# Two sums of squares on VectorE and a shorter inverse square root in a routed layer on eight cores

## The chip, the cores and the metric

The program runs on the 8 cores of one Trainium2 chip. Each core computes its own 1024 tokens and one further output row; the cores exchange nothing. The metric is the device time in microseconds of the slowest core.

## What is computed

A residual layer over x of shape (8, 1024, 256): layer norm, then a linear attention (a decayed running sum over the sequence, an RMS norm, an output projection) and a routed feed-forward layer, both added to x.

```python
xn = layernorm(x)                              # over the 256 dimensions, eps 1e-5
# routing, for each of the 8192 tokens
scores = softmax(xn @ w_gate.T)                # 8 experts
s = scores + expert_bias                       # in 4 groups of 2
keep the 2 best groups, in them the 2 best experts; weights = scores of those
routed_in = xn[token] * weights                # sorted as a grouped product by expert
...
out = shared(xn).at[flat_idx].add(routed_out)  # routed rows land on few output rows
return x + attention(xn) + out
```

Routing needs each token's logits divided by the token's standard deviation: the logits of x less its mean, times 1/sqrt(var + eps), with var = mean(x*x) - mean(x)^2. Every core does this for all 8192 tokens, since the places of the sorted rows depend on all of them. The 7168 tokens of the other cores come in transposed, 256 dimensions as two halves of 128 partitions.

## The kernel before, in words

The order of work on each engine is written out by hand, one block per engine; semaphores tie them together. There is no scheduler. `@block.tensor`, `@block.vector`, `@block.scalar`, `@block.gpsimd` and `@block.sync` each run their list in order, so an instruction that waits holds all that stands behind it on its engine.

**The squares.** The tokens of the other cores come in seven pieces of 1024 (j = 1 to 7). ScalarE squares piece j into `sq` or `sq_b` (`squares`, L345 to L352; both halves of the dimensions in one instruction of 2048 elements per partition) and raises `sq_ready`. On TensorE `route_x(j)` multiplies a piece by the gate's weights and by a column of 1/256, `route_squares(j)` (L885) multiplies the squares by the column of 1/256. Both go through `route_products` (L850): for each half of the dimensions, four products, one per quarter of the piece, added up in one PSUM bank `l_bank`. In the profile a float32 product stands as two records, so a piece of 8 products reads x16.

**The routing.** It is done in two batches (b = 0 and 1) of 32 token tiles. ScalarE copies a batch's sums out of PSUM (`copy_logits`), TensorE transposes them (`route_transposes`), and VectorE does the rest in one long list of small instructions (L549 to L698): `route_stats(b)` forms variance and inverse deviation (a first guess from the bits of the number, then three Newton steps of three instructions each, L571 to L577), `route_scale(b)` multiplies the logits by it (L585), ScalarE takes the exponential (`router_exp`, L364), and `route_scores`, `route_groups`, `route_ranks`, `own_part`, `route_rows` and `row_parts` pick the experts by comparisons. VectorE's list interleaves them with the gate products of the shared feed-forward part (`gate_mul`). In batch 0 a memset puts 1 in the place of the inverse deviation of the core's own tokens, which are normalized already.

**The order around the change.** VectorE: gate_mul(0, 0), route_stats(0), route_scale(0), `read_mean_squares` (whose result GpSimd raises to the power -1/2, L313), gate_mul(0, 1), route_scores(0), route_groups(0), and so on to the end of batch 0, then route_stats(1), route_scale(1), both gate products of tile 1, and the rest of batch 1. ScalarE: squares(4), squares(5), router_exp(0), squares(6), squares(7), the scaling of `wo`, copy_logits(1), two silu, the row's silu, router_exp(1), a first silu for its table (L404), then `drain_o(0)` (L411). TensorE: from route_x(4) on the pieces with products of the shared part between them, transposes, the row's products, `o_part(0)`, `d_part(0)`, then `o_part(1)`, which writes the PSUM bank that drain_o(0) empties (`o_drained`), and on through `d_part` and `o_part` (both L902) to the gather of the routed rows.

SP waits for `sq_routed` 5, the fifth piece's squares, before it issues the transfer of `w2` into the first half of `sq`; nothing but that transfer and the output's stand behind it.

Of the kernel before, what the change touches and what calls it, by code (L numbers as in the profile page):

```python
# [7 lines left out]
KC = DIM // P  # L8
# [19 lines left out]
HALF = CHUNK // 2  # L28
# [6 lines left out]
OWN_PARTS = 4  # L35
OT = NT * TT // OWN_PARTS
ROW_BUFS = 4
RSQRT_GUESS = 1597463007.0

# [5 lines left out]
OWN_TILES = NT * TT  # L45


def build(nc, x_t, x_own, x_row, small, w_up, w_down, w_o, w1, w2, w3, identity, consts, out_own, out_row):
    f32, f32r, bf16, i32 = mybir.dt.float32, mybir.dt.float32r, mybir.dt.bfloat16, mybir.dt.int32
    ALU = mybir.AluOpType  # L50
    ACT = mybir.ActivationFunctionType
    AX = mybir.AxisListType
    V, G, A, T = nc.vector, nc.gpsimd, nc.scalar, nc.tensor
# [8 lines left out]
    with ctx:  # L62
# [3 lines left out]
        def sem(name):  # L66
            return ctx.enter_context(nc.semaphore(name))
# [12 lines left out]
        sq_of = [sq, sq_b, sq, sq_b]  # L80
# [147 lines left out]
        sq_ready = sem("sq_ready")  # L228
# [102 lines left out]
        def _(act):  # L331
# [32 lines left out]
            def router_exp(b):  # L364
                act.wait_ge(scaled, b + 1)
                at = slice(CT * BATCHES[b][0], CT * BATCHES[b][1])
                A.activation(prob[:, at, :], prob[:, at, :], ACT.Exp).then_inc(exp_ready, 1)
# [89 lines left out]
        def _(dve):  # L457
# [68 lines left out]

            route_at = [0] * NB

            def mark(b, ins):

                route_at[b] += 1
                ins.then_inc(route_step[b], 1)

            def after(b, back=0):
                dve.wait_ge(route_step[b], route_at[b] - back)
# [13 lines left out]
            def route_stats(b):  # L549
# [14 lines left out]
                mark(b, V.tensor_scalar(nx, x, -0.5, None, ALU.mult))  # L564
# [6 lines left out]
                for _ in range(3):  # L571
                    mark(b, V.tensor_tensor(t, y, y, ALU.mult))
                    after(b)
                    mark(b, V.tensor_tensor(t, t, nx, ALU.mult))  # L574
                    after(b)
                    mark(b, V.scalar_tensor_tensor(y, t, 1.5, y, ALU.add, ALU.mult))
                    after(b)  # L577
                if b == 0:
                    mark(b, V.memset(tok_rstd[:, 0:OWN_TILES], 1.0))
                    after(b)  # L580
# [178 lines left out]
            gate_mul(0, 1)  # L759
            route_scores(0)  # L760
            route_groups(0)
# [68 lines left out]
        def _(pe):  # L830
# [54 lines left out]
            def route_squares(j, stop=False):  # L885

                a, h = j // 2, j % 2
                pe.wait_ge(sq_ready, j)
                route_products(a, [wsq[:, :]] * KC, [sq_of[a][:, k, :] for k in range(KC)], slice(h, h + 1),
                               stop=stop).then_inc(sq_routed, 1)  # L890
# [301 lines left out]
```

## Time and profile before

| | |
|---|---|
| time, median of 3 runs | 82.11 us (81.91 to 82.2) |
| the profiled execution | 82.7 us, span 80.9 us on core 3 |
| spans of the eight cores | 79.7 to 80.9 us, granted TensorE clock 1.000 on each |
| busy, share of the span | TensorE 74.1 us (92%), VectorE 58.0 (72%), ScalarE 46.3 (57%), GpSimd 9.8 (12%) |
| chain that ended last, by engine | VectorE 40%, TensorE 36%, DMA 7%, ScalarE 5% |

The span runs from the first to the last instruction on the core; the execution's own time has some 1.8 us around it. A busy share is an average over stages: where VectorE has 72% of the span, it has no idle time at all in some stretches and much in others. The chain follows the work that ended last back through what released each step. In timelines an instruction's row carries its start, its duration, and in brackets the engine's idle time ahead of it with what ended that; a row without brackets started with no idle time. Durations of neighbours overlap a little, so that the time from start to start is what an instruction costs in an unbroken row.

### The profile page before, as it was taken

Reading aid. Unit: us, or ns where it says so; the run is one execution under the profiler, and the core shown is the slowest. Engines: PE = TensorE matmul, PEld = TensorE weight load, DVE = VectorE, ACT = ScalarE, POOL = GpSimd, SP = SyncE. Lnnn points to the kernel's source line nnn. Section 1 sums busy time; section 2 is a strip of 40 time slices with the busy share of each in tenths; the row PEclk is TensorE's granted clock in tenths of the full one; section 3 lists DMA queues with packets and bytes.
Section 4 is the critical chain, followed back from the end, with each engine's and each line's share of the span. In section 5 each row is a group of like instructions: output and inputs, shape, how many; then the busy total and the mean of one; then the engine's idle time right before and its main releaser. Section 6 shows DMA issues by size and latency. Waiting matters only on the chain.

```text
span 80.9 us, 1891 instructions; the slowest of 8 cores (79.7 to 80.9 us)
## 1 busy us (share of the span) xinstructions
PE 74.1 (92%) x742; PEld 48.3 (60%) x742; DVE 58.0 (72%) x197; ACT 46.3 (57%) x66; POOL 9.8 (12%) x30
## 2 busy tenths in 40 slices
PE   3999679999998999999999997999899999999770
PEld 3999474564444543544453885468687876655660
DVE  2066987079998198999999899999890177499710
ACT  0343470899970899992193897426525942858000
POOL 6004673100000000700000200001500000000000
PEclk9999999999999999999999999999999999999999
DMA  0899999999999999729999810000000000003730
GB/s 0 240 151 229 321 308 312 362 338 324 330 334 314 294 354 302 260 58 326 225 290 298 314 73 0 0 0 0 0 12 0 0 0 0 0 0 127 266 142 1
DMA packets 4681, 13.96 MB, mean 173 GB/s; under 512 B 568, under 2 KB 832, under 8 KB 4544
## 3 DMA queue, kind: packets, MB, share of 16 engines
q1 hardware_dynamic: 4216, 13.63, 53.2%
q10 hardware_dynamic: 456, 0.21, 1.2%
q8 instruction: 6, 0.10, 0.6%
q14 instruction: 3, 0.02, 0.1%
HBM read 12.79 MB, written 1.05 MB: 171 GB/s over the span
## 4 chain that ended last, share of the span: by engine, by line
DVE 40%; PE 36%; DMA 7%; ACT 5%; issue 4%; POOL 3%; SPq 0%; POOLq 0%; DVEq 0%
PE pair L902 12%; DMA own<-x_own 7%; DVE e_sb L486 6%; PE pair L845 6%; PE pair L1066 4%; DVE xt L519 3%; DVE own L499 2%; PE pair L1010 2%; PE pair L1052 2%; DVE own L496 2%; PE pair L1033 2%; PE pair L836 2%; DVE newton_t L574 2%; ACT L404 2%; PE pair L925 2%
## 5 line engine op out<-in xcount | busy, mean ns | idle before, releaser
L845 PE MATMUL pair<-xnt,wup 128*128 128x512 f32 x32 | 16.0, 611 | 0.0
L454 ACT ACTIVATE xt<-pair 128x1024 f32<-128x1024 f32 x8 | 8.1, 1024 | 5.0 <-PE pair L1066 5.0
L925 PE MATMUL pair<-ones 128*128 128x128 f32 x54 | 9.6, 344 | 1.3 <-DVE ones_b L703 1.3
L925 PEld LDWEIGHTS pair<-ones 128*128 128x128 f32 x54 | 8.8, 253 | 1.5 <-DVE ones_b L703 1.3
L902 PE MATMUL pair<-wo,e_sb 128*128 128x256 f32 x32 | 7.9, 386 | 0.4 <-ACT xt L411 0.4
L845 PEld LDWEIGHTS pair<-xnt,wup 128*128 128x128 f32 x32 | 5.3, 189 | 5.0 <-issue 4.9
L902 PE MATMUL pair<-wdn,xn 128*128 128x256 f32 x32 | 8.0, 389 | 0.0
L351 ACT ACTIVATE sq_b<-xt 128x2048 f32<-128x2048 f32 x4 | 7.4, 1902 | 0.0
L857 PE MATMUL pair<-xt,wgx 128*32 128x256 f32 x112 | 7.4, 382 | 0.0
L902 PEld LDWEIGHTS pair<-wo,e_sb 128*128 128x128 f32 x32 | 5.8, 190 | 1.7 <-ACT xt L411 0.8
L902 PEld LDWEIGHTS pair<-wdn,xn 128*128 128x128 f32 x32 | 5.8, 190 | 1.7 <-issue 0.8
L798 DVE CAST ws_tr_sb<-pair 128x512 fp32r<-128x512 f32 x3 | 2.1, 692 | 5.6 <-PE pair L1052 5.6
L351 ACT ACTIVATE sq<-xt 128x2048 f32<-128x2048 f32 x3 | 5.6, 1905 | 0.0
L1066 PE MATMUL pair<-a_blk,ws_tr_sb 128*128 128x512 f32 x16 | 5.6, 442 | 0.0
L857 PEld LDWEIGHTS pair<-xt,wgx 128*32 128x32 f32 x112 | 3.3, 109 | 3.4 <-issue 1.5
L1077 PE MATMUL pair<-xt,ws 128*32 128x128 f32 x128 | 4.9, 278 | 0.1
L362 ACT ACTIVATE l_sb<-pair 128x512 f32<-128x512 f32 x2 | 1.2, 597 | 5.9 <-PE pair L857 5.9
L1077 PEld LDWEIGHTS pair<-xt,ws 128*32 128x32 f32 x128 | 3.1, 109 | 2.2 <-ACT xt L454 1.3
L857 PE MATMUL pair<-sq_b,wsq 128*32 128x256 f32 x64 | 4.2, 381 | 0.0
L374 ACT ACTIVATE xn<-own,shift,rstd 128x256 f32<-128x256 f32 x4 | 2.2, 593 | 3.5 <-POOL shift L303 3.5
L411 ACT ACTIVATE xt<-pair,rms 128x256 f32<-128x256 f32 x6 | 2.5, 470 | 2.2 <-PE pair L902 2.2
L343 ACT ACTIVATE xnt<-pair 128x512 f32<-128x512 f32 x4 | 2.2, 594 | 2.8 <-PE pair L836 2.8
(179 smaller groups left out, 128.1 us busy)
## 6 DMA issues: line engine op xcount, KB each, us to landing
xt<-x_t SPq DMA_DIRECT2D x7, 1024.0 KB, 17.6
xt<-w SPq DMA_DIRECT2D x4, 512.0 KB, 7.6
own<-x_own SPq DMA_DIRECT2D x4, 256.0 KB, 6.0
sq<-w SPq DMA_DIRECT2D x1, 1024.0 KB, 12.5
out_own<-own SPq DMA_DIRECT2D x4, 256.0 KB
wup<-w_up SPq DMA_DIRECT2D x1, 512.0 KB, 8.1
wdn<-w_down SPq DMA_DIRECT2D x1, 256.0 KB, 21.4
wo<-w_o SPq DMA_DIRECT2D x1, 256.0 KB, 19.0
```

Source lines behind the costliest of these rows:

```text
L343: A.activation(xnt[:, i, k, :], tp[i][k], ACT.Copy).then_inc(xnt_ready, 1)
L351: A.activation(sq_of[a][:, :, h * HALF:h * HALF + HALF], xt[:, :, HALF * j:HALF * j + HALF], ACT.Square).then_inc(sq_ready, 1)
L411: A.activation(o_part_sb[:, n, :], o_bank[:, t * DIM:(t + 1) * DIM], ACT.Copy, scale=rms[:, at:at + 1])\
L454: A.activation(s_rows[:, n % ROW_BUFS, :], z[n % 2][:, :], ACT.Silu).then_inc(row_act_ready, 1)
L486: V.tensor_tensor_scan(e_sb[:, k, TILE * i:TILE * i + TILE], lam[:, k:k + 1].to_broadcast([P, TILE]), xnt[:, i, k, :], start, ALU.mult, AL ...
L519: V.scalar_tensor_tensor(e_sq[:, k, :], e_sb[:, k, :], c_sq[:, k:k + 1], e_sb[:, k, :], ALU.mult, ALU.mult).then_inc(esq_ready, 1)
L845: last = T.matmul(up[i][2 * m + n], wup[:, k, cols], xnt[:, i, k, :], start=(k == 0), stop=(k == KC - 1))
L857: last = T.matmul(to[:, halves, :], w[:, SLOT * slot:SLOT * slot + SLOT], groups[:, c, halves, :], start=(start and j == 0), stop=(stop an ...
L902: last = T.matmul(bank_of[:, t * DIM:(t + 1) * DIM], rows_of(t, k), w[:, k, :], start=(k == 0), stop=(k == KC - 1))
L925: T.matmul(bank[6][:, 0:P], ones[:, :], ones[:, :], start=True, stop=True)
L1066: last = T.matmul(z[n % 2][:, j * TILE:(j + 1) * TILE], ws_t[q][:, at * P:(at + 1) * P], a_blk[:, :, :].rearrange("p t h -> p (t h)"), sta ...
L1077: last = T.matmul(p_acc[SLOT * c:SLOT * c + SLOT, :], ws[:, 8 * n + j, :], s_rows[:, n % ROW_BUFS, j * HID:(j + 1) * HID], start=(n == 0 a ...
```

## The change

Two edits. First, for pieces 5 and 6 of the squares VectorE adds the two dimension halves in place (`sum_squares`), and TensorE multiplies the sum alone, with half the products; it waits for the new semaphore `sq_added`. sum_squares(5) stands ahead of route_scores(0), sum_squares(6) behind it. Second, the inverse deviation takes one step of third order (four instructions) and one Newton step (three) in place of three Newton steps, with a constant factor of 8/3 on the result that the exponential's scale of 3/8 takes out again.

```diff
+SUMMED = (5, 6)
+RSQRT_UNIT = 3.0 / 8.0
...
-                A.activation(prob[:, at, :], prob[:, at, :], ACT.Exp).then_inc(exp_ready, 1)
+                A.activation(prob[:, at, :], prob[:, at, :], ACT.Exp, scale=RSQRT_UNIT).then_inc(exp_ready, 1)
...
+            def sum_squares(j):
+
+                dve.wait_ge(sq_ready, j)
+                at = slice(HALF * (j % 2), HALF * (j % 2) + HALF)
+                s = sq_of[j // 2]
+                V.tensor_tensor(s[:, 0, at], s[:, 0, at], s[:, 1, at], ALU.add).then_inc(sq_added, 1)
...
-                mark(b, V.tensor_scalar(nx, x, -0.5, None, ALU.mult))
+                mark(b, V.tensor_scalar(nx, x, -0.5 * RSQRT_UNIT * RSQRT_UNIT, None, ALU.mult))
...
-                for _ in range(3):
-                    mark(b, V.tensor_tensor(t, y, y, ALU.mult))
-                    after(b)
-                    mark(b, V.tensor_tensor(t, t, nx, ALU.mult))
-                    after(b)
-                    mark(b, V.scalar_tensor_tensor(y, t, 1.5, y, ALU.add, ALU.mult))
-                    after(b)
+                mark(b, V.tensor_tensor(t, y, y, ALU.mult))
+                after(b)
+                mark(b, V.tensor_tensor(t, t, x, ALU.mult))
+                after(b)
+                mark(b, V.scalar_tensor_tensor(t, t, -10.0 / 3.0, t, ALU.add, ALU.mult))
+                after(b)
+                mark(b, V.scalar_tensor_tensor(y, t, 5.0, y, ALU.add, ALU.mult))
+                after(b)
+                mark(b, V.tensor_tensor(t, y, y, ALU.mult))
+                after(b)
+                mark(b, V.tensor_tensor(t, t, nx, ALU.mult))
+                after(b)
+                mark(b, V.scalar_tensor_tensor(y, t, 1.5, y, ALU.add, ALU.mult))
+                after(b)
                 if b == 0:
-                    mark(b, V.memset(tok_rstd[:, 0:OWN_TILES], 1.0))
+                    mark(b, V.memset(tok_rstd[:, 0:OWN_TILES], 1.0 / RSQRT_UNIT))
...
             gate_mul(0, 1)
+            sum_squares(5)
             route_scores(0)
+            sum_squares(6)
             route_groups(0)
...
-                pe.wait_ge(sq_ready, j)
-                route_products(a, [wsq[:, :]] * KC, [sq_of[a][:, k, :] for k in range(KC)], slice(h, h + 1),
+                halves = range(KC)
+                if j in SUMMED:
+                    pe.wait_ge(sq_added, SUMMED.index(j) + 1)
+                    halves = range(1)
+                else:
+                    pe.wait_ge(sq_ready, j)
+                route_products(a, [wsq[:, :] for _ in halves], [sq_of[a][:, k, :] for k in halves], slice(h, h + 1),
                                stop=stop).then_inc(sq_routed, 1)
```

The instructions on VectorE from gate_mul(0, 1) into route_groups(0), before and then in the change (`xn<-xn,pair` is the gate product, `gscore` the first of route_groups; the lines of the changed file are some 16 higher):

```order
L492 TENSOR_TENSOR xn<-xn,pair 128x512 [waits up_ready,silu_ready]
L592 TENSOR_REDUCE total<-prob 128x32 [waits exp_ready]
L594 TENSOR_TENSOR score<-total,par 128x256 [waits route_a]
L597 TENSOR_TENSOR score<-score,prob 128x256 [waits route_a]
L606 TENSOR_TENSOR gscore<-score 128x128 [waits route_a]
L607 RECIPROCAL total<-total 128x32
L612 TENSOR_TENSOR xt<-gscore 128x128 [waits route_a]
```

```order
L494 TENSOR_TENSOR xn<-xn,pair 128x512 [waits up_ready,silu_ready]
L534 TENSOR_TENSOR sq<-sq 128x1024 [waits sq_ready]
L608 TENSOR_REDUCE total<-prob 128x32 [waits exp_ready]
L610 TENSOR_TENSOR score<-total,par 128x256 [waits route_a]
L613 TENSOR_TENSOR score<-score,prob 128x256 [waits route_a]
L534 TENSOR_TENSOR sq_b<-sq_b 128x1024 [waits sq_ready,route_a]
L622 TENSOR_TENSOR gscore<-score 128x128
L623 RECIPROCAL total<-total 128x32
L628 TENSOR_TENSOR xt<-gscore 128x128 [waits route_a]
```

The two sums stand ahead of the first reduction and ahead of `gscore`; the second also waits for the end of route_scores. All that follows on VectorE, batch 1 too, stands behind them.

The inverse deviation of batch 0 on VectorE, before and then in the change (batch 1 has the same without the memset):

```order
L572 TENSOR_TENSOR newton_t<-tok_rstd 128x32 [waits route_a]
L574 TENSOR_TENSOR newton_t<-newton_t,half_var 128x32 [waits route_a]
L576 SCALAR_TENSOR_TENSOR tok_rstd<-newton_t,tok_rstd 128x32 [waits route_a]
L572 TENSOR_TENSOR newton_t<-tok_rstd 128x32 [waits route_a]
L574 TENSOR_TENSOR newton_t<-newton_t,half_var 128x32 [waits route_a]
L576 SCALAR_TENSOR_TENSOR tok_rstd<-newton_t,tok_rstd 128x32 [waits route_a]
L572 TENSOR_TENSOR newton_t<-tok_rstd 128x32 [waits route_a]
L574 TENSOR_TENSOR newton_t<-newton_t,half_var 128x32 [waits route_a]
L576 SCALAR_TENSOR_TENSOR tok_rstd<-newton_t,tok_rstd 128x32 [waits route_a]
L579 MEMSET tok_rstd 128x8 [waits route_a]
```

```order
L580 TENSOR_TENSOR newton_t<-tok_rstd 128x32 [waits route_a]
L582 TENSOR_TENSOR newton_t<-newton_t,var 128x32 [waits route_a]
L584 SCALAR_TENSOR_TENSOR newton_t<-newton_t 128x32 [waits route_a]
L586 SCALAR_TENSOR_TENSOR tok_rstd<-newton_t,tok_rstd 128x32 [waits route_a]
L588 TENSOR_TENSOR newton_t<-tok_rstd 128x32 [waits route_a]
L590 TENSOR_TENSOR newton_t<-newton_t,half_var 128x32 [waits route_a]
L592 SCALAR_TENSOR_TENSOR tok_rstd<-newton_t,tok_rstd 128x32 [waits route_a]
L595 MEMSET tok_rstd 128x8 [waits route_a]
```

Seven dependent instructions stand where nine stood; each waits for the one ahead of it, as before.

TensorE from piece 5 on, before and then in the change (`xt,wgx` is route_x, `sq,wsq` and `sq_b,wsq` route_squares, `xnt,wup` a product of the shared part):

```order
L857 MATMUL pair<-xt,wgx 32x256 [waits xt_in4]
L857 MATMUL pair<-xt,wgx 32x256 x7
L857 MATMUL pair<-sq,wsq 32x256 [waits sq_ready]
L857 MATMUL pair<-sq,wsq 32x256 x7
L857 MATMUL pair<-xt,wgx 32x256 [waits xt_in5]
L857 MATMUL pair<-xt,wgx 32x256 x7
L845 MATMUL pair<-xnt,wup 128x512 [waits h_ready]
L845 MATMUL pair<-xnt,wup 128x512
L857 MATMUL pair<-sq_b,wsq 32x256 [waits sq_ready]
L857 MATMUL pair<-sq_b,wsq 32x256 x7
L857 MATMUL pair<-xt,wgx 32x256 [waits xt_in6]
L857 MATMUL pair<-xt,wgx 32x256 x7
```

```order
L875 MATMUL pair<-xt,wgx 32x256 [waits xt_in4]
L875 MATMUL pair<-xt,wgx 32x256 x7
L875 MATMUL pair<-sq,wsq 32x256 [waits sq_added]
L875 MATMUL pair<-sq,wsq 32x256 x3
L875 MATMUL pair<-xt,wgx 32x256 [waits xt_in5]
L875 MATMUL pair<-xt,wgx 32x256 x7
L863 MATMUL pair<-xnt,wup 128x512 [waits h_ready]
L863 MATMUL pair<-xnt,wup 128x512
L875 MATMUL pair<-sq_b,wsq 32x256 [waits sq_added]
L875 MATMUL pair<-sq_b,wsq 32x256 x3
L875 MATMUL pair<-xt,wgx 32x256 [waits xt_in6]
L875 MATMUL pair<-xt,wgx 32x256 x7
```

The squares of pieces 5 and 6 take four products in place of eight, and wait for VectorE's sums in place of ScalarE's squares; their places in the order are the same.

## Rows read from the trace of the kernel before

**Rows 1.** The page's first line: the span of the slowest core.

```profile
span 80.9 us, 1891 instructions; the slowest of 8 cores (79.7 to 80.9 us)
```

**Rows 2.** The chain of waits, in order of time; columns are start us, us, what.

```profile
46.13 0.47 DVE prob L585
46.63 0.03 ACT prob L367
...
47.09 1.28 ACT L404
...
48.60 0.85 ACT xt L411 x2
```

**Rows 3.** The timeline of VectorE, 28 to 65 us: start us, us, engine, line, instruction, count, idle before.

```profile
28.05 0.19 DVE L556 COPY newton_t<-pair 128x32 f32<-128x32 f32 x1 [2.04 <-PE pair L895]
...
29.47 0.18 DVE L572 TENSOR_TENSOR newton_t<-tok_rstd 128x32 f32<-128x32 f32 x1
...
31.63 0.46 DVE L585 TENSOR_TENSOR prob<-prob,tok_rstd 128x288 f32<-128x288 f32 x1
...
32.08 0.68 DVE L492 TENSOR_TENSOR xn<-xn,pair 128x512 f32<-128x512 f32 x1
32.67 0.41 DVE L592 TENSOR_REDUCE total<-prob 128x32 f32<-128x256 f32 x1
...
33.58 0.42 DVE L597 TENSOR_TENSOR score<-score,prob 128x256 f32<-128x256 f32 x1
34.04 0.30 DVE L606 TENSOR_TENSOR gscore<-score 128x128 f32<-128x128 f32 x1
...
45.47 0.40 DVE L574 TENSOR_TENSOR newton_t<-newton_t,half_var 128x32 f32<-128x32 f32 x1
...
64.43 0.69 DVE L798 CAST ws_tr_sb<-pair 128x512 fp32r<-128x512 f32 x1 [3.60 <-PE pair L1052]
```

**Rows 4.** The timeline of ScalarE, 30 to 46 us.

```profile
30.86 1.28 ACT L367 ACT_TABLE_LOAD   x1
...
32.50 3.71 ACT L351 ACTIVATE sq_b<-xt 128x2048 f32<-128x2048 f32 x2
...
45.31 1.28 ACT L367 ACT_TABLE_LOAD   x1
```

**Rows 5.** The timeline of TensorE, 33 to 51 us.

```profile
33.46 1.05 PE L857 MATMUL pair<-sq,wsq 128*32 128x256 f32 x16
34.33 1.05 PE L857 MATMUL pair<-xt,wgx 128*32 128x256 f32 x16
...
37.22 1.07 PE L857 MATMUL pair<-sq_b,wsq 128*32 128x256 f32 x16
...
47.05 1.99 PE L902 MATMUL pair<-wdn,xn 128*128 128x256 f32 x8
49.49 1.99 PE L902 MATMUL pair<-wo,e_sb 128*128 128x256 f32 x8 [0.44 <-ACT xt L411]
```

**Rows 6.** The timeline of VectorE, its long operations in SBUF at 22 and 72 us.

```profile
22.05 1.28 DVE L519 SCALAR_TENSOR_TENSOR xt<-e_sb,c_sq 128x1024 f32<-128x1024 f32 x1
...
72.08 1.23 DVE L499 TENSOR_TENSOR own<-own,xt 128x1024 f32<-128x1024 f32 x1
73.23 0.69 DVE L496 TENSOR_TENSOR own<-own,xt 128x512 f32<-128x512 f32 x1
```

**Rows 7.** The timeline of GpSimd, 31 to 46 us.

```profile
32.24 1.63 POOL L313 TENSOR_TENSOR rms<-rms,power 128x8 f32<-128x8 f32 x1 [17.62 <-DVE rms L524]
45.37 0.45 POOL L315 TENSOR_TENSOR row_h<-row_act,row_up 64x128 f32<-64x128 f32 x1 [11.50 <-ACT row_up L401]
```

**Rows 8.** The timeline of TensorE, its first 11 us.

```profile
1.32 5.78 PE L925 MATMUL pair<-ones 128*128 128x128 f32 x28 [1.32 <-DVE ones_b L703]
...
7.30 1.58 PE L925 MATMUL pair<-ones 128*128 128x128 f32 x12
...
10.64 0.66 PE L836 MATMUL pair<-ident,xn 128*128 128x128 f32 x4 [1.32 <-ACT xn L374]
```

More of the change, by code:

```diff
@@ L227, in build @@
         o_added, y_ready = sem("o_added"), sem("y_ready")
-        sq_ready = sem("sq_ready")
+        sq_ready, sq_added = sem("sq_ready"), sem("sq_added")
         x_routed, sq_routed = sem("x_routed"), sem("sq_routed")
```

## The prediction

> **What bounds the kernel now.** I read the chain of waits first, then the order of time on VectorE, ScalarE and TensorE around the changed lines, and last the rows that price what is new.
>
> The page's first line gives a span of 80.9 us on the slowest core, with all eight between 79.7 and 80.9 us [rows 1]: the cores run alike, so one core's story is the program's. In the middle of the chain [rows 2] the reader is to see a hand-over between three engines: VectorE multiplies the second batch's logits by the inverse deviations (L585, 46.13 to 46.60), ScalarE takes their exponential (L367, from 46.63), loads a table (L404, 47.09), and drains the first pair of o tiles (L411, 48.60); then TensorE starts the next pair, o_part(1), at 49.49 after 0.44 us of idling for that drain [rows 5]. Two things make this VectorE's chain. First, ScalarE was held by VectorE and not by its own table load: the load that began at 45.31 and takes 1.28 was over at 46.59, VectorE was done at 46.13 + 0.47 = 46.60, and the exponential began at 46.63 [rows 2, 4]. That is a tie, so any lateness of VectorE is passed on whole from here, while an earliness would meet the table load. Second, VectorE has no idle time in the whole stretch before: its last idle row is the 2.04 us ahead of L556 at 28.05, the next one is at 64.43 [rows 3]. Between them it works through the routing of batch 0 and then of batch 1. So what is added to or taken from VectorE between 28.05 and 46.13 moves L585 of batch 1 by as much, and with it ScalarE's drain and TensorE's o_part(1).
>
> TensorE is the busier engine over the whole span, but in this stretch it is not the one that is waited for: it finishes d_part(0) at 47.05 + 1.99 = 49.04 and idles until 49.49 [rows 5].
>
> **The change, part by part.** *The inverse deviations.* Nine dependent steps on 32 elements per partition become seven, in both batches. In batch 0 the nine steps and the little memset run from 29.47 to 31.63, 2.16 us for ten, and the memset stays [rows 3]; a step is 0.22 us (its row says 0.18, plus the hand-over to the next). Two steps fewer save 0.45 us per batch, 0.90 in all, each on VectorE's unbroken chain. Each kind of the new steps is already among the old ones (two-tensor products, and the three-operand form with a constant), so I take the same price. That VectorE's steps here are short and their number is what costs is what makes this half a real gain. The three constants that change (the memset's value, half_var's factor, the exponential's scale) add no instruction.
>
> *The two sums on VectorE.* sum_squares(5) goes between the gate product and the first reduction of route_scores(0), sum_squares(6) behind route_scores(0). Each adds two float32 operands in SBUF, 1024 elements per partition. The kernel has an instruction of just that form at its end: L499 takes 1.23 us, and the next, which doesn't depend on it, starts 73.23 - 72.08 = 1.15 later [rows 6]. Both sums have an independent successor, so I take 1.15 each, 2.30 in all. From below the half-sized add gives no lower price: its 0.69 less the 0.08 by which neighbours overlap is 0.61, twice that 1.22. As a floor I take 1.07, the row less that overlap once more. From above, the 1024-element three-operand instruction at 22.05, under full DMA traffic, took 1.28 [rows 6].
>
> Do the sums wait? The fifth square is done before ScalarE's table load at 30.86; the gate product at 32.08 starts 0.45 earlier in the changed kernel, 31.63, and keeps its 0.59 (32.08 to 32.67) [rows 3, 4]. So sum_squares(5) runs from 32.22 to 33.37. Batch 0's exponential is ready by then (ScalarE goes on to the squares at 32.50), so route_scores(0) starts at 33.37 in place of 32.67, takes the same 1.37 (32.67 to 34.04) and ends at 34.74. squares(6) ends half way through its row, 32.50 + 3.71/2 = 34.36 [rows 4]: no wait. sum_squares(6) runs from 34.74 to 35.89, and route_groups(0), which started at 34.04, now starts at 35.89: 1.85 us late. Behind it stand the rest of batch 0 and all of batch 1 on VectorE's queue; with batch 1's two steps saved, L585 of batch 1 comes 1.85 - 0.45 = 1.40 us late.
>
> *TensorE.* Two of the seven pieces of squares need one product per quarter in place of two. A piece is 0.87 us (33.46 to 34.33), so 0.87 us of TensorE's work goes [rows 5]. It now waits for the sums instead of the squares: the first at 33.46 for a sum that ends 1.23 after its start, at 33.45, a stall of 0.1 us at most; the second at 37.22 less 0.43 for one that ends at 35.97, none. The gain is worth nothing while o_part(1) waits for ScalarE's drain: TensorE comes to the drain about 0.8 us earlier and waits 0.44 + 0.8 + 1.4, some 2.6 us, in place of 0.44.
>
> *What is behind it.* ScalarE's exponential moves to 48.03, its table load and the drain follow in order, o_part(1) starts at 50.89. After that TensorE, ScalarE and VectorE are all 1.4 us late together, so no later wait gives anything back. w2's transfer, released by the fifth piece of squares, is needed only at the very end. GpSimd's rms finishes some 15 us before the drain needs it [rows 2, 7].
>
> **Sum:** +2.30 - 0.90 + 0.00 = +1.40 us. The profiled execution took 82.7 (its span of 80.9 and 1.8 around it), which would become 84.1; it stands 0.6 above the median of 82.11, which becomes **83.5 us**.
>
> *One row moves the small change.* A step at 45.47 took 0.40, over twice its like at 29.47, while GpSimd's row_h (45.37 to 45.82) ran [rows 3, 7]. row_h will fall elsewhere in VectorE's chain; that is 0.2 us either way.
>
> **The rivals.** *A: TensorE's clock falls in the new gap.* The wait of some 2.6 us is longer than any idle row since the first work: before 10.64 it idled 1.32 and went on [rows 8]. What the slow level costs the kernel's first rows show: 28 products of ones took 5.78 us, and 12 of the same shape a little later 1.58, so 28 would have taken 3.7; a return from the slow level costs about 2.1 us. If the gap lets the clock fall on any core, the o and d products after it pay that: 83.5 + 2.1 = 85.6. (The granted clock reads 1.00 in those first rows too, as in every slice, so the pace has to be read.) Against it: the gap stands between stretches of solid work. I give it 9 in 100. (The Trainium skill, "TensorE: Matmul & The Clock Gate", section on what is actually happening, says that an idle array is throttled from 2.4 to 1.2 GHz and gets the fast clock back by sustained activity. No row here shows a fall, only the rise in the first 7 us; by that rule, if this gap is idle enough, the time is rival A's.)
>
> *B: a sum is held up by GpSimd.* In the changed kernel GpSimd's power of rms, 1.63 us, starts at about 31.79 and still runs when sum_squares(5) is to start at 32.22. If the sum had to wait for its end at 33.42, that is 1.2 us more: 84.7. Against it: L597 at 33.58, also with two operands in SBUF, took 0.42 with its start inside that power's 32.24 to 33.87, and passed 0.46 later to the next [rows 3, 7]. For it: the step of 45.47. I give it 6 in 100. (The Trainium skill, "SBUF — State Buffer", section "Who interferes with whom", says that a VectorE instruction with two SBUF inputs and a GpSimd instruction that reads SBUF exclude one another, the later one waiting to the end. L597 speaks against that for the power, the step of 45.47 for it by 0.2 us; by the rule in full the time is this rival's.)
>
> *C: not slower, because TensorE ends the stretch.* If the sums cost VectorE less than the four steps give back, o_part(1) would come earlier and TensorE's 0.87 would count. The place is the same hand-over; the point from which it decides is a sum of 0.45 us, over twice as fast as the row of half the size. With sums that cost nothing, L585 is 0.90 earlier, the table load ahead of it 0.87 earlier, and the time is 82.1 - 0.87 = 81.2. The two float32 adds of SBUF tensors run at one speed per element [rows 6], so: faster 3 in 100, about even (sums near 0.45 to 0.6) 3 in 100.
>
> That the change does not do what it says I leave at nothing: the instruction order shows the sums, the four halved products and the missing steps.
>
> **How the numbers follow.** The forecast itself has 79 in 100, with its own range from 83.1 (sums at 1.07, row_h in a better place) to 84.0 (sums at 1.28 with 0.2 more from row_h). The range to be given takes in B and a little of the measurement's own spread (81.91 to 82.2): 82.9 to 84.8; A and C stay outside with 15 in 100. About 0.3% (0.25 us) is what a measurement of this kernel can tell from no change: faster by more 0.03, within 0.03, slower by more 0.94.
>
> **What would show it.** Right: two new VectorE rows of 1.2 us near 32.2 and 34.7, seven steps of 0.22 per batch, the second batch's scaling near 47.5, the drain near 50.0, and ahead of o_part(1) a TensorE idle time of 2 to 3 us put down to ScalarE's drain. Wrong: sums of well under 1 us, idle time of VectorE ahead of a sum, the scaling of batch 1 at its old place, products behind the gap at the pace of the first rows, or a delay at o_part(1) that is gone by the end.

## The result and the profile after

| | before | after |
|---|---|---|
| time, median of 5 runs each | 82.15 us | 85.65 us (85.46 to 85.88) |
| ratio | | 1.0423 (1.0391 to 1.0456) |
| median span of the cores whose clock stayed at 1.000 | 80.3 us | 81.2 us |
| cores of the profiled execution whose mean clock was 0.979 | none | 4 of 8 |
| time less the slowest core's span, median | 1.8 us | 2.68 us |

The change costs 3.5 us; foreseen were 1.4, and the time lies above the range. Three terms make it up: the routing is late by 1.0, TensorE's clock falls on some cores and costs those 1.7, and some 0.9 (2.68 less 1.8) lies outside every core's span. (Medians are of all executions: in some of them, also of the kernel before, a core loses its clock at another place, which e4's trace shows once, and ends 2 to 3 us late; the ratios leave most of those out.)

**VectorE** is late as the prediction worked it out, by a little less. The timeline of VectorE in the changed kernel, core 3 (start us, us, engine, line, instruction, count, idle before), answers to [rows 3]:

```profile
27.51 0.19 DVE L565 COPY newton_t<-pair 128x32 f32<-128x32 f32 x1 [2.05 <-PE pair L918]
...
28.94 0.18 DVE L580 TENSOR_TENSOR newton_t<-tok_rstd 128x32 f32<-128x32 f32 x1
...
30.64 0.46 DVE L601 TENSOR_TENSOR prob<-prob,tok_rstd 128x288 f32<-128x288 f32 x1
...
31.69 1.22 DVE L534 TENSOR_TENSOR sq<-sq 128x1024 f32<-128x1024 f32 x1
32.82 0.41 DVE L608 TENSOR_REDUCE total<-prob 128x32 f32<-128x256 f32 x1
...
34.19 1.22 DVE L534 TENSOR_TENSOR sq_b<-sq_b 128x1024 f32<-128x1024 f32 x1
35.33 0.28 DVE L622 TENSOR_TENSOR gscore<-score 128x128 f32<-128x128 f32 x1
...
46.27 0.19 DVE L590 TENSOR_TENSOR newton_t<-newton_t,half_var 128x32 f32<-128x32 f32 x1
46.49 0.19 DVE L592 SCALAR_TENSOR_TENSOR tok_rstd<-newton_t,tok_rstd 128x32 f32<-128x32 f32 x1
46.72 0.46 DVE L601 TENSOR_TENSOR prob<-prob,tok_rstd 128x288 f32<-128x288 f32 x1
```

No row has a bracket after the first, so VectorE's row is unbroken again. The sums cost 32.82 - 31.69 = 1.13 and 35.33 - 34.19 = 1.14. The first batch's inverse deviation took 30.64 - 28.94 = 1.70 in place of 2.16. From the first row to the scaling of batch 1 it is 46.72 - 27.51 = 19.21; before it was 46.13 - 28.05 = 18.08 [rows 3]. That is 1.13 late, not 1.40: no step of batch 1 was stretched, as the one of 0.40 was before.

**ScalarE and TensorE** follow. The timeline of ScalarE, core 3, answers to [rows 4] and to the second half of [rows 2]:

```profile
43.97 1.28 ACT L369 ACT_TABLE_LOAD   x1
47.21 0.44 ACT L369 ACTIVATE prob<-prob 128x288 f32<-128x288 f32 x1 [1.96 <-DVE prob L601]
47.67 1.28 ACT L406 ACT_TABLE_LOAD   x1
48.97 0.20 ACT L406 ACTIVATE silu_first<-power 128x1 f32<-128x1 f32 x1
49.18 0.84 ACT L413 ACTIVATE xt<-pair,rms 128x256 f32<-128x256 f32 x2
```

The timeline of TensorE, core 3, answers to [rows 5]; under it that of core 0:

```profile
45.71 1.99 PE L925 MATMUL pair<-wdn,xn 128*128 128x256 f32 x8
50.07 3.68 PE L925 MATMUL pair<-wo,e_sb 128*128 128x256 f32 x8 [2.37 <-ACT xt L413]
53.68 1.92 PE L1033 MATMUL pair<-xt,row_x 128*32 128x512 f32 x16
```

```profile
49.65 1.99 PE L925 MATMUL pair<-wo,e_sb 128*128 128x256 f32 x8 [2.36 <-ACT xt L413]
51.58 1.92 PE L1033 MATMUL pair<-xt,row_x 128*32 128x512 f32 x16
```

The reader is to see two things. The gap ahead of o_part(1), 0.44 us before, is 2.37: the old 0.44, the 0.8 that TensorE gained, and the 1.13. And behind it the same eight records took 3.68 us on core 3 and 1.99 on core 0; the next work starts 3.61 later on the one and 1.93 on the other, a loss of 1.7. From the start of o_part(1) to that of the next products of `wdn` it is 5.40 to 5.46 us on cores 1, 2, 3 and 6 and 3.78 on the four others, so each of the four loses 1.6 to 1.7. Windows of core 3, with the granted clock (PEclk) behind the busy times of the engines:

```profile
47.00:50.10 3.10, 0.73 (x5) 0.30 (x3) 3.00 (x8) 2.85 (x8) 0.00 (x0) 1.00 0.01 3
50.00:53.80 3.80, 3.73 (x12) 2.52 (x16) 3.66 (x16) 0.69 (x5) 0.00 (x0) 0.55 0.00 0
53.00:56.00 3.00, 3.00 (x20) 0.89 (x20) 2.90 (x13) 1.17 (x3) 0.00 (x0) 0.90 0.00 0
```

Right behind the gap the granted clock is 0.55, so for nearly all of that window it is the lower of the two levels, 1.2 of 2.4 GHz; then it comes back. In the profiled execution this befell cores 1, 2, 3 and 6, and over five executions 21 of 40 cores stood at 0.979; of the kernel before, run beside the experiments, only 23 of 384 stood below 0.99. The slowest core sets the time, and each of the five executions had at least four such cores, so each of them paid.

**Outside the span** the page has one line that differs, in the section on DMA queues (packets, MB, share). Before, and then after:

```profile
q8 instruction: 6, 0.10, 0.6%
```

```profile
q8 instruction: 5, 0.08, 0.3%
```

TensorE has 726 product records now and had 742 (the eight products left out are two records each). The sixth packet of instructions is gone, and the time around the span is some 0.9 longer. What these have to do with one another, e5, e6 and e10 ask.

### The profile page after: what moved, and what is told of

It is laid out like the page before. It is cut to its first block, busy times and chain, and to the rows that moved or that the text cites. A ratio compares the mean times of both kernels' runs of the same rounds, so it can differ in the third digit from the quotient of the medians.

```text
span 82.8 us, 1858 instructions; the slowest of 8 cores (81.1 to 83.1 us)
## 1 busy us (share of the span) xinstructions
PE 74.8 (90%) x726; PEld 48.2 (58%) x726; DVE 59.4 (72%) x195; ACT 46.4 (56%) x66; POOL 9.7 (12%) x30
## 4 chain that ended last, share of the span: by engine, by line
DVE 39%; PE 36%; DMA 10%; ACT 4%; issue 4%; SPq 2%; POOL 1%; POOLq 0%; DVEq 0%
PE pair L925 13%; DMA wup<-w_up 10%; PE pair L863 6%; DVE e_sb L488 6%; PE pair L1089 4%; DVE xt L521 3%; PE pair L1033 3%; DVE own L501 2%; PE pair L1075 2%; DVE own L498 2%; PE pair L1056 2%; SPq L260 2%; ACT L406 2%; DVE sq_b L534 1%; PE pair L1100 1%
## 5 line engine op out<-in xcount | busy, mean ns | idle before, releaser
L925 PE MATMUL pair<-wo,e_sb 128*128 128x256 f32 x32 | 9.3, 437 | 2.4 <-ACT xt L413 2.4
L925 PEld LDWEIGHTS pair<-wo,e_sb 128*128 128x128 f32 x32 | 6.5, 213 | 3.9 <-ACT xt L413 2.8
L473 DVE BATCH_NORM_STATS2 stats<-own 128x6 f32<-128x256 f32 x8 | 3.0, 418 | 0.9 <-DMA own<-x_own 0.8
```

The lines of the kernel that those rows point to most:

```text
L473: V.bn_stats(stats[:, t, :], own[:, t, :]).then_inc(stat_step, 1)
L925: last = T.matmul(bank_of[:, t * DIM:(t + 1) * DIM], rows_of(t, k), w[:, k, :], start=(k == 0), stop=(k == KC - 1))
```

## The experiments

The theory after the result was the sum of the three terms. The rivals were that the sums or the steps cost something else than their rows show, that the sixteen missing records matter by themselves, and that the time outside the span is chance.

**e1: the steps alone.** The kernel before with the new inverse deviation, and nothing else; as an edit of the changed kernel:

```diff
-SUMMED = (5, 6)
+SUMMED = ()
...
-            sum_squares(5)
             route_scores(0)
-            sum_squares(6)
             route_groups(0)
```

> The shorter inverse square root alone, no sums, TensorE's pieces as before. Theory (the clock falls in the long gap ahead of o_part(1), and the gap comes from VectorE's lateness plus TensorE's earliness): VectorE reaches the second batch's scaling 0.9 us earlier, but ScalarE's table load still ends at its old time, so o_part(1) does not move, its gap stays near 0.44 us and no core's clock falls: 82.1 us, the same within 0.3. Rival (VectorE's chain alone sets the end): 81.2 us. Rival (something else in the change, such as the new steps, brings the slow clock): cores below 1.000 here too, 84 us or more.

82.82 us, ratio 1.0019 (0.9987 to 1.005): no difference. TensorE's gap ahead of o_part(1) is 0.42, the clock 1.000 on all cores of the profiled execution. What VectorE gains here meets the table load ahead of the exponential, as the prediction said of an earliness, and it does so in batch 0 already. VectorE, core 7:

```profile
32.77 0.42 DVE L608 TENSOR_REDUCE total<-prob 128x32 f32<-128x256 f32 x1 [0.33 <-ACT prob L369]
```

From the first row to the scaling of batch 1 it is 45.55 - 28.18 = 17.37 there, 0.71 less than before and not the whole 0.90, and nothing of that reaches the time. (In the changed kernel the first sum stands ahead of this reduction, and VectorE has no such wait.)

**e2: the sums alone.** The kernel before with its three Newton steps, and the sums:

```diff
...
             gate_mul(0, 1)
+            sum_squares(5)
             route_scores(0)
+            sum_squares(6)
             route_groups(0)
...
```

> The two sums alone, three Newton steps as before. Theory: VectorE is 2.27 us late at the second batch's scaling (two sums at 1.13 to 1.14), the gap ahead of o_part(1) is 0.44 + 0.87 + 2.1 to 2.3, some 3.4 us, the clock falls on more cores than the four or so of the changed kernel and costs about 1.9 us there: 86.3 to 86.8 us. Rival (the clock falls by chance, not by the length of the gap): about the same number of slow cores as the changed kernel, four or five of eight.

87.66 us, ratio 1.0709 (1.0653 to 1.0766), above what was expected. The expectation had left out the term outside the span: here too there are 5 packets of instructions, and 2.7 us around the span. The gap is 2.81 to 2.83 and the clock fell behind it on 5 of 8 cores of the profiled execution. Core 1's row, TensorE timeline:

```profile
50.77 3.78 PE L917 MATMUL pair<-wo,e_sb 128*128 128x256 f32 x8 [2.81 <-ACT xt L412]
```

On three of the five the loss is 1.5 to 1.6, much as before; on cores 1 and 3 it is 3.0 (6.79 and 6.78 us from o_part(1) to the next products of `wdn`, 3.78 where the clock held). Over the four executions 21 of 32 cores stood below 0.99, against 21 of 40 in the changed kernel. That is too near to exclude the rival: whether the longer gap takes the clock from more cores stays open.

**e3: products in the gap, too many.** The changed kernel with sixteen products of ones ahead of o_part(1), to hold the clock:

```diff
             d_part(0)
+            pe.wait_ge(silu_ready, 4)
+            keep_clock(16)
             o_part(1)
```

> The changed kernel with 16 products of ones on TensorE between d_part(0) and o_part(1), some 1.9 us at 0.118 each, so that the gap ahead of o_part(1) is about 0.4 us again while VectorE's lateness stays. Theory: no core's clock falls, what is left is VectorE's lateness of 1.1 us: 83.2 us, spans 81.0 to 82. Rival (the slow clock comes from something else than this gap): cores below 1.000 as before, 85.6 us.

84.69 us, ratio 1.0265 (1.0234 to 1.0296). The clock stayed at 1.000 on all eight cores, but a product of ones is two records, and 32 outlast the gap, as the TensorE timeline shows:

```profile
48.03 3.73 PE L948 MATMUL pair<-ones 128*128 128x128 f32 x32
51.60 1.89 PE L925 MATMUL pair<-wo,e_sb 128*128 128x256 f32 x8
```

o_part(1) came some 1.1 us after ScalarE's drain had ended (49.65 + 0.84). The 83.2 expected was missed for that reason. So the run shows that the clock can be held, not what that is worth; e7 holds it with half as many.

**e7: the same with eight.** `keep_clock(8)` in the place of `keep_clock(16)`.

> The changed kernel with 8 products of ones (16 records, 1.9 us; the 16 products of the earlier run were 32 records and took 3.73, more than the gap) between d_part(0) and o_part(1). Theory: an idle time of about 0.5 us is left, no clock falls, o_part(1) starts at its old place in the changed kernel, TensorE's list has its old length: spans 81 to 82, time 1.0 to 1.1 us above the kernel before, what VectorE's lateness alone costs. Rival: clocks fall all the same, 3.4 us above.

83.4 us, ratio 1.0115 (1.0082 to 1.0148). TensorE timeline:

```profile
47.58 1.95 PE L948 MATMUL pair<-ones 128*128 128x128 f32 x16
50.15 1.99 PE L925 MATMUL pair<-wo,e_sb 128*128 128x256 f32 x8 [0.62 <-ACT xt L413]
```

The products fill the gap up to 0.62, the clock stays, the sixteen added records bring the sixth packet back (1.79 around the span), and 1.0 us is left. That is VectorE's lateness by itself, and the two other terms gone at once: 85.65 less 83.4 is 2.25, and with the 0.26 by which the kernel before, run beside it, was slower (82.41 for 82.15) 2.51, against 1.7 + 0.9.

**e4: the sums for nobody.** VectorE's sums go to a spare tensor and TensorE multiplies both halves, as before:

```diff
-SUMMED = (5, 6)
+SUMMED = ()
...
-                V.tensor_tensor(s[:, 0, at], s[:, 0, at], s[:, 1, at], ALU.add).then_inc(sq_added, 1)
+                V.tensor_tensor(spare[:, :], s[:, 0, at], s[:, 1, at], ALU.add).then_inc(sq_added, 1)
```

> VectorE does everything as in the changed kernel, but its two sums go to a spare tensor that nothing reads; TensorE keeps its eight products per piece and waits for the squares. Theory: the gap ahead of o_part(1) is 0.44 + 1.1 = 1.5 us in place of 2.36, since TensorE does not come earlier; the clock holds on all or most cores and the time is 83.2 us, less than the changed kernel with its 0.87 us less of TensorE work. Rival (it is VectorE's lateness itself, or any gap, that brings the slow clock): 85.5 us.

85.78 us, near the rival's 85.5, and without a ratio: in each of the four executions some cores lost their clock. The trace of one shows where, and it is not at o_part(1). With TensorE's work back, the gap is 1.57, and behind it o_part(1) took 1.99 on all eight cores of the profiled execution; the cores at 1.000 have spans of 81.3 in the median, some 1.0 above the kernel before, and 1.82 us lie around the slowest. So VectorE's added work makes the lateness, and on these eight cores a gap of 1.57, without the 0.8 of TensorE's own saving, left the clock alone. In the three other executions 10 of 24 cores stood at 0.934 to 0.936; where they lost their clock is not recorded, so that the shorter gap is safe on every core is not shown. The one fall in the trace lies early, behind another wait. Core 7, TensorE timeline, and under it core 0:

```profile
12.10 1.75 PE L865 MATMUL pair<-xnt,wup 128*128 128x512 f32 x2 [1.79 <-DMA wup<-w_up]
...
52.58 1.99 PE L927 MATMUL pair<-wo,e_sb 128*128 128x256 f32 x8 [1.57 <-ACT xt L415]
```

```profile
10.94 1.13 PE L865 MATMUL pair<-xnt,wup 128*128 128x512 f32 x2 [0.55 <-DMA wup<-w_up]
```

Where TensorE waited 1.79 for a transfer, the two records behind took 1.75; where it waited 0.55, 1.13. The longest early wait that left a clock alone in these traces is 1.71 (e2, core 5).

**e5: products at the end.** The changed kernel with eight products of ones behind its last, which nothing waits for:

```diff
             last.then_inc(routed, 1)
+            keep_clock(8)
```

> The changed kernel with 8 products of ones behind the last instruction of TensorE's list, where nothing waits for them; they bring TensorE's list back to its old length (742 records for 726). Theory: the 0.8 us by which the changed kernel's time grew outside its span (2.6 between span and time in place of 1.8) comes with the shorter list, whose last fetch of instructions moves from inside the span to behind it (5 packets on the instruction queue in place of 6). So: clocks and spans as in the changed kernel (four or so cores at 0.979, slowest span 83), 6 packets, and 1.8 between span and time: 84.8 to 85.0 us. Rival (the 0.8 us belongs to the cores whose clock fell): 2.6 between span and time as before, 85.6 us.

85.59 us, ratio 1.0373 (1.0086 to 1.066); the ratio rests on two executions only. The three in which no core's mean clock is under 0.97 took 84.95 to 85.15, against 82.33 to 82.51 of the kernel before, run beside it: 2.6 to 2.7. With 742 records there are 6 packets again and 1.8 around the span, while the gap (2.36) and the fall of the clock (5 of 8 cores) are as they were. Only the third term went. And e7 has the same eight products in the gap in place of the end: the same list of 742 records and the same late routing, but the clock held, and three of its four executions took 83.28 to 83.41. The 1.7 between the medians of these (85.11 and 83.39) is the clock's fall alone.

**e6: fewer products, no sums.** The kernel before with the second dimension half left out of the squares of pieces 5 and 6, so that the variances of their tokens hold half the sum:

```diff
+SUMMED = (5, 6)
...
-                route_products(a, [wsq[:, :]] * KC, [sq_of[a][:, k, :] for k in range(KC)], slice(h, h + 1),
+                halves = range(1) if j in SUMMED else range(KC)
+                route_products(a, [wsq[:, :] for _ in halves], [sq_of[a][:, k, :] for k in halves], slice(h, h + 1),
```

> TensorE's part of the change alone: the kernel before, with pieces 5 and 6 of the squares multiplied for the first half of the dimensions only, without any sum (the second half of their squares is left out, so those tokens' variances are wrong). VectorE is not late. Theory: TensorE comes 0.87 us earlier to o_part(1) and waits 1.3 us in place of 0.44; that gap is too short for the clock, all cores stay at 1.000 and the spans are those of before, 80.9; the shorter list moves an instruction fetch behind the span, so the time is 0.8 us above the kernel before. Rival (a saving on TensorE is worth nothing but costs nothing): the time of before. Rival (any longer gap takes the clock): cores at 0.979, 2 us more or worse.

83.31 and 83.84 us in the two executions in which no core lost its clock, against 82.33 to 82.51; with two of four, no ratio. TensorE has 0.87 less to do, and the kernel is 0.8 to 1.5 slower. TensorE timeline and the queue's line of the page:

```profile
49.40 1.99 PE L904 MATMUL pair<-wo,e_sb 128*128 128x256 f32 x8 [1.34 <-ACT xt L412]
```

```profile
q8 instruction: 5, 0.08, 0.4%
```

The saved 0.87 is idle time ahead of o_part(1), 1.34 in place of 0.44, behind which the clock stays. Spans are as before (79.7 to 80.8 in the profiled execution, 80.4 in the median); 2.5 to 2.8 us lie around them in place of 1.8. So the shorter list alone makes the third term, without a sum on VectorE or a fall of the clock: 0.7 to 1.0 on these two.

**e8: the table load out of the way.** ScalarE's first silu, which is there to load its table, moves from ahead of the drain of o to behind the two small copies after it, in the changed kernel:

```diff
             router_exp(1)
-            act.wait_ge(power_set, 1)
-            A.activation(silu_first[:, :], power[:, :], ACT.Silu)
...
             A.activation(row_rms[:, :], p_ms_row, ACT.Copy).then_inc(row_ht_ready, 1)
+            act.wait_ge(power_set, 1)
+            A.activation(silu_first[:, :], power[:, :], ACT.Silu)
             drain_d(0)
```

> The changed kernel with ScalarE's first silu and its table load (1.28 + 0.2 us) moved from ahead of drain_o(0) to behind the row's two copies. Theory: drain_o(0) follows the exponential at once, 1.5 us earlier, the gap ahead of o_part(1) shrinks from 2.36 to about 0.9 us, no clock falls, and TensorE's saving begins to count: spans 79.6 to 80.5; the time is 2.6 us above the span, so about that of the kernel before, within 0.3 us. Rival (VectorE's lateness sets the end further down, at the counts of picked experts): 1.1 us above the kernel before.

83.61 us, ratio 1.0133 (1.0078 to 1.0188). The gap is 0.87 and no clock falls behind it. Spans come down to the kernel before's (80.2 in the median), not below it as I had thought; the list is still the short one (5 packets, 2.7 around the span). So the time is 1.1 above the kernel before, where the same within 0.3 was expected. That is the rival's number, but not its reason: the spans are not late, and 0.9 lies outside them.

**e10: e8 and the products at the end.** The edits of e8 and of e5 together.

> The changed kernel with ScalarE's first silu moved and 8 products of ones at the end of TensorE's list, so that nothing of the clock and of the instruction fetch is left of its cost. Theory: 1.8 us between span and time, all clocks held, spans 79.5 to 80.8: the time of before within 0.2 us, because VectorE's 1.1 us now decide at the count of picked experts what TensorE gains. Rival (TensorE's 0.87 us count in full): 0.9 us below the kernel before.

82.62 us, ratio 1.001 (0.9984 to 1.0036): even with the kernel before. Against e8 the only difference is eight products behind the last, which bring the sixth packet back, and the time around the span goes from 2.7 to 1.81. TensorE timeline:

```profile
48.87 1.99 PE L925 MATMUL pair<-wo,e_sb 128*128 128x256 f32 x8 [0.86 <-ACT xt L411]
```

TensorE still waits 0.86 there: its saving is idle time even with the table load gone, since VectorE is 1.0 late.

**e11: the sums on GpSimd.** As e10, with the sums on GpSimd, the fifth ahead of its power of rms and the sixth behind it:

```diff
...
+            sum_squares(5)
             pool.wait_ge(ms_read, 1)
             G.tensor_tensor(rms[:, :], rms[:, :], power[:, :].to_broadcast([P, OWN_TILES]), ALU.pow).then_inc(rms_ready, 1)
+            sum_squares(6)
...
```

> As the padded kernel with the late table load, but GpSimd makes the two sums (the first ahead of its power of rms, the second behind it), so VectorE is 1.1 us early and TensorE 0.87. If GpSimd's sums and VectorE's instructions with two operands in SBUF run side by side: o_part(1) 1.3 us earlier, up to 1.1 us below the kernel before. If they exclude one another: VectorE's small instructions stretch by some 1 to 3 us under each sum, VectorE is late at the second batch's scaling and the time is 1 to 4 us above.

84.68 us, ratio 1.0271 (1.0201 to 1.0342), worse. GpSimd's timeline, and under it VectorE's:

```profile
30.64 2.35 POOL L319 TENSOR_TENSOR sq<-sq 128x1024 f32<-128x1024 f32 x1 [16.16 <-ACT sq L362]
33.47 1.65 POOL L323 TENSOR_TENSOR rms<-rms,power 128x8 f32<-128x8 f32 x1 [0.47 <-DVE rms L535]
35.67 2.51 POOL L319 TENSOR_TENSOR sq_b<-sq_b 128x1024 f32<-128x1024 f32 x1 [0.56 <-ACT sq_b L362]
```

```profile
30.90 2.41 DVE L603 TENSOR_TENSOR prob<-prob,tok_rstd 128x288 f32<-128x288 f32 x1
...
34.80 0.43 DVE L615 TENSOR_TENSOR score<-score,prob 128x256 f32<-128x256 f32 x1
...
35.88 2.38 DVE L633 TENSOR_TENSOR xt<-gscore 128x64 bf16<-128x64 f32 x1
38.18 0.18 DVE L635 TENSOR_TENSOR grank<-xt 128x64 bf16<-128x64 bf16 x1
```

VectorE has no sum here and is late all the same. Its scaling of batch 0, 0.46 in the changed kernel, took 2.41 and ended (33.31) soon after GpSimd's sum (32.99); L633, which took 0.21 there, began 0.2 after GpSimd's second sum and ended with it, at 38.2. TensorE waited 1.65 for that sum, and the scaling of batch 1 came at 49.03, 49.03 - 27.77 = 21.26 after batch 0's start (19.21 in the changed kernel). While GpSimd raised rms to its power (33.47 to 35.12) L615 kept its 0.43. (The Trainium skill, "SBUF — State Buffer", section "Who interferes with whom", says that VectorE with two inputs in SBUF and GpSimd reading SBUF share a port that one of them holds for its whole instruction. The two sums agree with it, 2.41 for 0.46 and 2.38 for 0.21; the power does not.)

**e9 and e12: the late table load without sums.** e9 is e1 with e8's edit, e12 the kernel before with e8's edit alone.

> The shorter inverse square root alone (TensorE's list and the squares as before), and ScalarE's first silu with its table load moved behind the row's two copies. Theory: the exponential still waits for its own table load, but drain_o(0) follows it at once, so TensorE's 0.44 us ahead of o_part(1) go, and VectorE, 1.1 us early, is not in the way: 0.4 us below the kernel before. Rival (the end is set elsewhere): the time of before.

> The kernel before with nothing changed but the place of ScalarE's first silu. Theory: drain_o(0) comes 1.5 us earlier and TensorE's 0.44 us ahead of o_part(1) go; VectorE's row parts end at 57.54 and the count is read at 57.69, so only some 0.15 us of it arrive: 0.1 to 0.2 us below the kernel before. Rival: 0.4 us below, as with the shorter inverse square root.

e9 82.16 us, ratio 0.9938 (0.9907 to 0.9969); e12 81.89, ratio 0.9916 (0.9886 to 0.9947): both a little faster than the kernel before. The cores whose clock stayed at 1.000 have spans of 79.5 in the median in both, 0.7 below the 80.2 of the kernel before: more than any of the expectations, and no difference between the two. ScalarE's timeline in e12, and under it TensorE's:

```profile
46.55 0.44 ACT L367 ACTIVATE prob<-prob 128x288 f32<-128x288 f32 x1
47.02 0.84 ACT L409 ACTIVATE xt<-pair,rms 128x256 f32<-128x256 f32 x2
```

```profile
46.98 1.99 PE L902 MATMUL pair<-wdn,xn 128*128 128x256 f32 x8
48.81 1.89 PE L902 MATMUL pair<-wo,e_sb 128*128 128x256 f32 x8
```

The drain ends at 47.86, ahead of the end of d_part(0), and TensorE goes on without a wait: o_part(1) starts 1.83 after d_part(0), where it started 49.49 - 47.05 = 2.44 after it [rows 5], which is 0.61 of the 0.7. I had thought VectorE would be the next to be waited for; it isn't there, the drain is 1.1 ahead of TensorE. The shorter inverse deviation has nothing to add, since VectorE is not waited for there either. e9 and e12 are the best versions of the study.

## Why the prediction missed

**What held: the hand-over and the prices.** The hand-over from VectorE by ScalarE to o_part(1) is the place. A sum was priced at 1.15 and cost 1.13 and 1.14; the steps at 0.45 a batch and saved 0.46. No sum waited, and TensorE waited for none. The gap was put at some 2.6 us and was 2.37. e4 and e7 show that little behind gives the lateness back: 1.0 of the 1.13 us is left on cores whose clock stays.

**Off by a size.** The sum of 1.40 was 1.13. The one row moved was row_h, put at 0.2 either way: before, it had stretched a step of batch 1 to 0.40; now no step is stretched, which is 0.2 of the 0.27.

**The step that failed: the clock in the gap, which the sum put at nothing.** As rival A it was named, with place and price, and given 9 in 100, for the reason that "the gap stands between stretches of solid work". No row spoke for that. The longest idle time that the rows showed the clock to survive was 1.32 [rows 8] (1.51 on core 5 of that trace), and the gap foreseen was some 2.6; on four of eight cores the work on both sides did not hold the clock. It fell on about half of the cores, and with eight cores and the slowest counting, half of the cores is every execution. (The rule of the Trainium skill quoted there, that an idle array is throttled to 1.2 GHz, is on "TensorE: Matmul & The Clock Gate", section on what is actually happening; the trace agrees, 0.55 behind the gap.) The price of 2.1 came out as 1.7. So the engines behind o_part(1) were not 1.4 late together, as the prediction had them, but 1.0 on the cores that kept their clock and some 2.7 on the slowest.

**The step that was not seen: "1.8 around it".** The prediction carried the time around the span over as a constant. It was 2.68, and the shorter list alone makes it so: e6 has only that, e5 and e10 take only that back. So it is by luck that rival A's 85.6 meets the measured 85.65: 2.1 for 1.7, 1.4 for 1.0, and 0.9 not counted.

How a shorter list lengthens the time around the span is inferred. A packet is 0.10/6 = 0.016 MB of instructions in all these kernels, and the longer time goes with 5 packets (the changed kernel, e2, e6 and e8); with 6 packets, in all the others, it is 1.8. It is a step and not a price per record: e3's 758 records have 6 packets and 1.8 like the 742 of the kernel before. I take it that the last block of instructions is then fetched behind the last product, where nothing hides it; no row shows that fetch. (The Trainium skill, "Runtime: NRT & Kernel Launch", section "Instruction fetch mechanics", says that instructions come in blocks of 16 KiB ahead of their use; the packets' size agrees.)

**Rival B** did not happen: the first sum started at 31.69 inside GpSimd's power (31.25, 1.63 long) and took 1.22, as the second did. What holds VectorE up is a GpSimd instruction of another kind, as e11 shows. GpSimd's row in the changed kernel:

```profile
31.25 1.63 POOL L315 TENSOR_TENSOR rms<-rms,power 128x8 f32<-128x8 f32 x1 [17.23 <-DVE rms L526]
```

**Rival C** did not happen either: the sums had their price. e1 shows its other half, that an earlier VectorE meets the table load: the steps alone gave nothing.

## What to carry to other kernels

Work taken off an engine that is not waited for becomes idle time, and on TensorE idle time can cost more than the work did: add the saving and the lateness into one gap, compare it with the longest gap that the trace shows the clock to survive, and with many cores count a fall on any of them as a fall. Before moving work from one engine to another, look at what the hand-over itself holds that needn't be there: one table load moved by a few instructions gave 0.7 us here, more than any part of the change. And compare the time around the span too, since a list a few instructions shorter or longer can change it.

## What the hardware showed that I had not expected

- Behind a gap of 2.35 to 2.37 us the clock fell on 4 of 8 cores of the profiled execution (e5: 2.35 to 2.38, 5 of 8), behind one of 2.81 to 2.83 on 5 of 8; behind 1.57 on none of 8 (e4). Cores with the same program and a gap equal within 0.02 us went different ways.
- Sixteen product records fewer, 726 for 742, cost some 0.9 us outside the span, and eight products of ones behind the last gave it back.
- A GpSimd sum of 1024 elements per partition took 2.35 and 2.51 us where VectorE's took 1.22, and held a VectorE instruction of two SBUF operands from 0.21 up to 2.38.
